# Graph network on one core: VectorE operands in PSUM, and list gathers that accumulate onto filled rows

**Profile.** The page is one execution under the profiler, slowest core; times in us unless marked ns, Lnnn a source line. Parts: engine busy times, 40 slices in busy tenths (PEclk is TensorE's granted clock), DMA queues, the critical chain, the costliest instruction groups (busy, mean ns, idle before and its releaser), DMA issues. The chain is left out here.

```text
span 6385.3 us, 82908 instructions
## 1 busy us (share of the span) xinstructions
PE 2251.2 (35%) x19219; PEld 1733.9 (27%) x19220; DVE 2946.7 (46%) x4993; ACT 965.2 (15%) x1397; POOL 3477.2 (54%) x3335
## 2 busy tenths in 40 slices
PE   2001212210000646777786456677496300000001
PEld 1001112110000424655565245556482100000000
DVE  9315677764534545756675233444344322222221
ACT  0201112210058011221221101111004100000000
POOL 0365777677720057657553367766100277777774
PEclk9999999999955668988898577888698755555555
DMA  9320000000068433222221233322309432222221
GB/s 412 116 30 11 5 5 6 6 4 3 5 212 307 165 64 65 61 57 59 55 55 31 48 38 46 49 47 46 136 2 367 166 50 51 54 53 53 49 50 35
DMA packets 360018, 490.75 MB, mean 77 GB/s; under 512 B 242303, under 2 KB 266112, under 8 KB 359936
## 3 DMA queue, kind: packets, MB, share of 16 engines
q0 software_dynamic: 118064, 135.36, 13.1%
q1 hardware_dynamic: 225072, 271.66, 12.7%
q10 hardware_dynamic: 16800, 82.74, 3.1%
HBM read 367.05 MB, written 122.44 MB: 77 GB/s over the span
## 5 line engine op out<-in xcount | busy, mean ns | idle before, releaser
L1717 POOL DMA_INDIRECT gathered<-TAB,gat_idx x1000 | 1190.1, 1190 | 319.0 <-issue 302.2
L874 POOL DMA_INDIRECT PAIR<-pair,pair_at x876 | 963.3, 1100 | 339.5 <-issue 339.2
L2214 POOL DMA_INDIRECT e_rows<-FEATURES,e_idx x876 | 840.9, 960 | 274.7 <-issue 266.3
L1744 PE MATMUL banks<-own_thirds,ident_b 128*128 128x468 bf16 (+1 forms) x1800 | 483.7, 381 | 572.6 <-DMA gathered<-TAB,gat_idx 506.6
L1795 PEld LDWEIGHTS banks<-at_z,ident 128*128 128x128 f32 x4900 | 616.6, 194 | 37.5 <-issue 30.9
L1795 PE MATMUL banks<-at_z,ident 128*128 128x156 f32 (+1 forms) x4900 | 617.0, 289 | 20.8 <-DVEq L1921 20.8
L2322 DVE TENSOR_TENSOR e_z<-e_rows,e_attr 128x512 f32 x116 | 80.3, 692 | 928.2 <-DMA e_rows<-FEATURES,e_idx 849.1
L802 PE MATMUL banks<-differs,ident_b 128*128 128x32 bf16 (+6 forms) x3642 | 191.9, 221 | 843.6 <-DVEq L746 843.6
L1937 ACT COPY at_z<-banks 128x468 f32<-128x468 f32 (+1 forms) x600 | 309.5, 528 | 1131.6 <-PE banks L1756 822.2
L2393 PE MATMUL banks<-ident,oxt 128*64 128x128 f32 x25 | 6.7, 419 | 1324.2 <-ACT oxt L2381 1324.2
L802 PEld LDWEIGHTS banks<-differs,ident_b 128*128 128x128 bf16 x3642 | 183.5, 119 | 849.2 <-issue 849.2
(11 more groups left out here) (408 smaller groups left out, 4530.5 us busy)
## 6 DMA issues: line engine op xcount, KB each, us to landing
PAIR<-fill ACTq DMA_DIRECT2D x25, 3200.0 KB, 34.7
rows<-PAIR SPq DMA_DIRECT2D x100, 800.0 KB
prow<-PAIR SPq DMA_DIRECT2D x25, 3200.0 KB
at_codes<-CODES SPq DMA_DIRECT2D x50, 768.0 KB
KEPT<-A SPq DMA_DIRECT2D x25, 800.0 KB, 14.6
A<-KEPT SPq DMA_DIRECT2D x25, 800.0 KB, 22.1
gathered<-TAB,gat_idx POOLq DMA_INDIRECT x1000
PAIR<-pair,pair_at POOLq DMA_INDIRECT x876
```

What stands on the lines that cost most here:

```text
L874: pool.indirect_dma_start(g["PAIR"], at, pair[:, k, c, :], None, bounds_check=OFF - 1, oob_is_err=False).then_inc(rest_out if j else first ...
L1717: pool.indirect_dma_start(G[:, b, c, :], None, left, at).then_inc(g_in[b], 16)
L1744: pe.matmul(out, g["ident_b"][:, :], row, start=(third == 0), stop=False, skip_group_check=True)
L2214: pool.indirect_dma_start(G[:, k, c, :], None, table, at).then_inc(g_in[q], 16)
```

**Starting point.**

| what | value |
|---|---|
| time, median of 3 | 6391.77 us (6391.4 to 6391.79) |
| time of the profiled execution | 6387.43 us |
| its span | 6385.3 us |
| busy share of GpSimd (POOL) | 54% |
| busy share of VectorE (DVE) | 46% |
| busy share of TensorE matmuls (PE) | 35% |
| busy share of ScalarE (ACT) | 15% |
| scatters of `scatter_pairs`, first to last start | 542.4 to 1808.1 us |
| list gathers of both attentions, first to last start | 2249.5 to 4462.9 us |

**Task.**

```python
def _gatv2_conv(x, src, dst, Wl, bl, Wr, br, att, bias, Hh, Cc):
    s, d = _add_self_loops(src, dst)
    xl = (x @ Wl + bl).reshape(N, Hh, Cc)
    xr = (x @ Wr + br).reshape(N, Hh, Cc)
    e = jax.nn.leaky_relu(xl[s] + xr[d], NEG_SLOPE)
    logits = jnp.einsum('ehc,hc->eh', e, att)
    m = jax.ops.segment_max(logits, d, num_segments=N)
    a = jnp.exp(logits - m[d])
    denom = jax.ops.segment_sum(a, d, num_segments=N)
    a = a / (denom[d] + 1e-16)
    out = jax.ops.segment_sum(xl[s] * a[:, :, None], d, num_segments=N)
    return out.reshape(N, Hh * Cc) + bias
...
incoming_norm = _segment_softmax(edge_attrs, to_, n)
outgoing_norm = _segment_softmax(edge_attrs, from_, n)
norm = jnp.sqrt(incoming_norm * outgoing_norm)
```

**Patch.** In `scatter_pairs` the keys, the weights, the running maximum (`new`), the list of lanes and the row of tile numbers that VectorE's long operations read as one operand are kept in a PSUM bank; small copies bring keys and weights there. In `attend` the attention row and the logits lie in PSUM. TensorE and ScalarE no longer touch the gathered rows on their way: ScalarE fills each gather buffer with copies of the destination's right row, the gathers accumulate onto them, and VectorE reads logits and weighted rows straight from the buffer. The logits of picked and of gathered rows are made in two parts. A gather buffer comes free when the rows have been weighted, and own rows are fetched two tiles ahead instead of one, after VectorE has seen the gathers of the present tile land.

```diff
+        beside = bank(g, 7)
+        keys_p, weights_p = beside[:, 0:S], beside[:, S:2 * S]
+        new = beside[:, 2 * S:4 * S].rearrange("p (c k) -> p c k", c=2)
+        left_p, tile_row = beside[:, 4 * S:4 * S + LW], beside[:, 4 * S + LW:4 * S + LW + LS]
...
+                    st.after(dve.tensor_copy(keys_p, a[:, 0, :]))
...
+                        sq.mark(dve.tensor_copy(weights_p, b[:, 1, :]))
                         dve.wait_ge(differs_free, n + 1)
-                        sq.after(dve.tensor_tensor(differs[:, :, :], free_bcast(a[:, 0, :], 0, S),
+                        sq.after(dve.tensor_tensor(differs[:, :, :], free_bcast(keys_p, 0, S),
                                                    free_bcast(b[:, 0, :], S, 0), ALU.not_equal))
...
-                                                          in1=free_bcast(b[:, 1, :], S, 0), op0=ALU.mult, op1=ALU.add))
+                                                          in1=free_bcast(weights_p, S, 0), op0=ALU.mult, op1=ALU.add))
...
-        lg = s.sb("lg", [P, NS, heads])
+        beside = g["banks"][:, 6:8, :].rearrange("p a n -> p (a n)")
+        lg = beside[:, 0:NS * heads].rearrange("p (k h) -> p k h", h=heads)
+        arow_p = beside[:, NS * heads:NS * heads + hc]
...
             def tile(t, b, i, last):
                 halves = list_halves(pool, g, t)
-                if not last:
-                    wait_count(pool, nid_in[1 - b], 16 * (i + 1 + b), g["pool_turns"])
-                    wait_count(pool, own_free, t + 1, g["pool_turns"])
-                    own_rows(1 - b)
                 wait_count(pool, idx_in[b], i * 16 + 16, g["pool_turns"])
-                wait_count(pool, g_free[b], i + 1, g["pool_turns"])
+                wait_count(pool, filled[b], i + 1, g["pool_turns"])
 
                 def gather(j):
                     for c in range(LH * j, LH * j + LH):
                         at = bass.IndirectOffsetOnAxis(ap=gi[:, b, c:c + 1], axis=0)
-                        pool.indirect_dma_start(G[:, b, c, :], None, left, at).then_inc(g_in[b], 16)
+                        pool.indirect_dma_start(G[:, b, c, :], None, left, at, compute_op=ALU.add)\
+                            .then_inc(g_in[b], 16)
...
                     with pool.Else():
-                        pool.memset(G[:, b, LH * j:LH * j + LH, 0:hc], 0.0).then_inc(blank[b], 1)
                         pool.memset(G[:, b, LH * j:LH * j + LH, hc:wd], -BIG).then_inc(blank[b], 1)
                 extras(pool, prev, nx, gather_extra)
                 pool.reg_mov(prev, extra_of(pool, g, t))
+                if not last:
+                    wait_count(pool, nid_in[b], 16 * (i + 2), g["pool_turns"])
+                    wait_count(pool, own_free, t + 1, g["pool_turns"])
+                    own_rows(b)
...
-                for k in range(nl):
-                    wait_count(pe, z_copied, t * (ng + nl) + ng + k + 1, g["pe_turns"])
-                    out = bank(g, k % ZB)[:, 0:gw * wd]
-                    own_first(out, b)
-                    mm = pe.matmul(out, g["ident"][:, :], G[:, b, k * gw:(k + 1) * gw, :].rearrange("p k w -> p (k w)"),
-                                   start=False, stop=True, skip_group_check=True)
-                    mm.then_inc(z_ready, 1)
...
+                def logits(some, lo, hi):
+                    st.after(dve.scalar_tensor_tensor(out=zt[:, lo:hi, :], in0=some[:, :, 0:hc], scalar=0.0,
+                                                      in1=free_bcast(arow_p, hi - lo, 0), op0=ALU.max, op1=ALU.mult))
+                    st.after(dve.tensor_reduce(lg[:, lo:hi, :], by_head(zt[:, lo:hi, :]), AX.X, ALU.add))
+                    st.after(dve.tensor_tensor(lg[:, lo:hi, :], lg[:, lo:hi, :], some[:, :, hc:wd], ALU.add))
...
+                logits(zb[:, 0:NZ], 0, NZ)
...
+                wait_count(dve, g_in[b], dve.snap(gathered[b], min_val=1, max_val=T * LB * 16), g["v_turns"])
+                wait_count(dve, blank[b], i * (LB // LH - 1) + LB // LH - 1, g["v_turns"])
+                dve.sem_inc(gi_free[b], 1)
                 dve.sem_inc(own_free, 1)
...
+                logits(Gb, NZ, NS)
...
+                st.mark(dve.tensor_tensor(by_head(zb[:, 0:NZ, :]), by_head(zb[:, 0:NZ, :]),
+                                          free_bcast(lg[:, 0:NZ, :], 0, chans), ALU.mult))
+                st.after(dve.tensor_tensor(by_head(zb[:, NZ:NS, :]), by_head(Gb), free_bcast(lg[:, NZ:NS, :], 0, chans),
+                                           ALU.mult))
+                dve.sem_inc(g_free[b], 1)
                 dve.sem_inc(wgt_ready, 1)
...
+            def fill(b, i):
+
+                wait_count(act, own_in[b], i * 16 + 16, g["act_turns"])
+                wait_count(act, g_free[b], i + 1, g["act_turns"])
+                act.copy(G[:, b, :, :], own[:, b, 1, :].unsqueeze(1).to_broadcast([P, LB, wd])).then_inc(filled[b], 1)
...
             def tile(t, b, i, last):
                 wait_count(act, ex_ready, t + 1, g["act_turns"])
-                act.activation(z[:, b, :, hc:wd], lg[:, :, :], ACT.Exp).then_inc(ex_done, 1)
+                act.activation(z[:, b, :, hc:wd], lg, ACT.Exp).then_inc(ex_done, 1)
+                act.activation(lg, lg, ACT.Exp).then_inc(ex_done, 1)
                 extras(act, prev, nx, extra_weights)
                 act.reg_mov(prev, extra_of(act, g, t))
                 if not last:
                     copy_picked(t + 1, 1 - b)
+                    fill(b, i + 1)
```

More of the change, by code:

```diff
@@ L564, in scatter_pairs @@
         acc = s.sb("acc", [P, 2, S])
-        new = s.sb("new", [P, 2, S])
+        beside = bank(g, 7)
+        keys_p, weights_p = beside[:, 0:S], beside[:, S:2 * S]
+        new = beside[:, 2 * S:4 * S].rearrange("p (c k) -> p c k", c=2)
+        left_p, tile_row = beside[:, 4 * S:4 * S + LW], beside[:, 4 * S + LW:4 * S + LW + LS]
         edges = s.sb("edges", [P, S])
@@ L580, in scatter_pairs @@
         first_out, rest_out = s.sem("first_out"), s.sem("rest_out")
-        tile_row = s.sb("tile_row", [P, LS])
         left = s.sb("lane_left", [P, LW])
@@ L603, in scatter_pairs @@
         block = ctx.enter_context(nc.Block())
-        T_STEPS, U_STEPS, Q_STEPS = 1, 13, 11
-        LANE_STEPS = 8 + 2 * (LW // 8)
+        T_STEPS, U_STEPS, Q_STEPS = 1, 14, 12
+        LANE_STEPS = 9 + 2 * (LW // 8)
         code_groups = -(-T // 4)
@@ L650, in take_lanes @@
                 ln.mark(dve.tensor_copy(left[:, :], key[:, bass.ds(t, 1), :].squeeze(1)))
+                ln.mark(dve.tensor_copy(left_p, key[:, bass.ds(t, 1), :].squeeze(1)))
                 ln.after(dve.tensor_tensor(same[:, :, :], free_bcast(high[:, bass.ds(t, 1), :].squeeze(1), LS, 0),
-                                           free_bcast(tile_row[:, :], 0, LW), ALU.is_equal))
-                ln.after(dve.tensor_tensor(masked[:, :, :], same[:, :, :], free_bcast(left[:, :], LS, 0), ALU.mult))
+                                           free_bcast(tile_row, 0, LW), ALU.is_equal))
+                ln.after(dve.tensor_tensor(masked[:, :, :], same[:, :, :], free_bcast(left_p, LS, 0), ALU.mult))
                 ln.after(dve.tensor_reduce(best[:, :], masked[:, :, :], AX.X, ALU.max))
@@ L715, in _ @@
             ln = Steps(dve, lane_steps)
-            ln.after(dve.tensor_copy(tile_row[:, :], g["iota_f"][:, 0:LS]))
+            ln.after(dve.tensor_copy(tile_row, g["iota_f"][:, 0:LS]))
             pairs = dve.alloc_register("v_pairs")
@@ L737, in _ @@
                     wait_count(dve, a_in, (base + r) * 16 + 16, g["v_turns"])
+                    st.after(dve.tensor_copy(keys_p, a[:, 0, :]))
+                    dve.sem_inc(g["v_turns"], 1)
                     with dve.Fori(0, rounds) as q:
@@ L1530, in block_column @@
                               skip_runtime_bounds_check_because="the tables are sized for it")
-NS = LS + LB + 1
+NZ = LS + 1
+NS = NZ + LB
 ZB = 4
@@ L1559, in attend @@
     gw = 3 if 6 * wd > 512 else 6
-    ng, nl = LS // gw, LB // gw
-    assert LS % gw == 0 and LB % gw == 0 and gw * wd <= 512 and ng % ZB == 0 and nl % ZB == 0
+    ng = LS // gw
+    assert LS % gw == 0 and gw * wd <= 512 and ng % ZB == 0 and NS * heads + hc <= 2 * 512
     with ExitStack() as ctx:
@@ L1591, in attend @@
                                                ("nid_in", "own_in", "idx_in", "g_in", "blank")]
-        gi_free, g_free = [[s.sem(f"{n}{b}") for b in range(2)] for n in ("gi_free", "g_free")]
+        gi_free, g_free, filled = [[s.sem(f"{n}{b}") for b in range(2)] for n in ("gi_free", "g_free", "filled")]
         own_free, own_split, pick_ready = s.sem("own_free"), s.sem("own_split"), s.sem("pick_ready")
@@ L1602, in attend @@
         block = ctx.enter_context(nc.Block())
-        O_STEPS, T_STEPS, E_STEPS, X_STEPS = 5, 11, 5, 13
+        O_STEPS, T_STEPS, E_STEPS, X_STEPS = 5, 13, 5, 13
         def tiles(eng, tile):
@@ L1700, in gather_extra @@
                     pool.indirect_dma_start(GX[:, c, :], None, left, at).then_inc(x_in, 16)
```

(70 more changed lines are left out.)

**Effect.** New time over old: 1.0173, so slower.

The changed kernel takes 6500.28 us (median of 4, 6498.64 to 6510.03) against 6391.78 us before: ratio 1.0173, 95% interval 1.0155 to 1.019. It is 108.5 us slower, clear of the scatter of the runs; as the difference is under 2%, it counts as "same" in the prediction's three classes.

A forecast was written before the change was run, and what follows sets the result against it. GpSimd, preparing one indirect DMA after another, was taken to bound scatter and gate attention. Savings of 85 us in scatter, 170 in the first layer and 90 in the second gave 6391.8 - 345 = about 6045 us, between 5890 and 6230 us.

The forecast's parts named there:

- The prediction's sum: Scatter and both attention layers: 85 + 170 + 90 = 345 us saved, with VectorE's own work about the same.
- rival: Attention's 1000 list gathers: accumulating at 1.6 us instead of 0.94 us each adds 660 us, about 6700 us; slower 0.11.
- a shorter wait in attention: VectorE's wait for copies of gathered rows, 290.2 and 253.5 us: 170 us saved in the first layer, 90 in the second.
- Scatter: Scatter stage: blocking costs the 876 scatters 105 us, nearly all of it on the path; 85 us taken as saved.
- Blocking by operands: VectorE operations with two large SBUF operands block GpSimd, 250 us in attention, 105 in scatter; PSUM operands end most.
- landing time: Attention: GpSimd fetches next own rows only once VectorE has seen gathers land, which limits the gain; no separate size given.

**Why the prediction was wrong.**

The main cause: a list gather that accumulates holds GpSimd 1.54 us, a plain one 0.945 us (medians of 1000 each), so 1000 of them add about 595 us to an engine that VectorE waits for in both attention layers (199.1 and 516.0 us in the changed kernel). Taking only the accumulation out of the changed kernel, so that the right row is missing from the gathered rows, brought it from 6500.3 to 6062.1 us; putting only the accumulation into the kernel before brought that from 6384.5 to 6768.4 us. The rest of the change, taken together, makes the kernel faster.

- **The step that failed.** The prediction's sum had no term for accumulating: it counted an accumulating gather like a plain one (0.94 us). It named the other case, 1.6 us each and about 6700 us in all, as a rival, and gave "same" a chance of 0.03 and "slower" one of 0.11. No row of the trace before had an accumulating DMA, so this was a term put at nothing without a measurement behind it, multiplied by 1000 on an engine that issues one DMA after another. Measured, a gather took 1.54 us, and accumulating cost 431 us of the kernel's time: it took the kernel from 322.4 us faster than its runs of before, with plain gathers, to 108.5 us slower. A range that leaves such a case out is too narrow: its upper end stood at 6230 us.
- **The rival's size.** The rival had the right mechanism and almost the right price, but added the whole 660 us to the time. Of the 586 us by which the gathers became longer (1555.8 us in all against 970.2 us for plain ones), about 120 us fell into time in which GpSimd had waited for VectorE ahead of the own rows (279.7 us with plain gathers, 159.7 us with accumulating ones).
- **The gain.** The prediction said 345 us from shorter gathers, shorter scatters and a shorter wait in attention. With plain gathers in the changed order, which leave out the addition of the right row, the kernel is 6384.5 - 6062.1 = 322 us faster. That the sum came so near is luck: in the first layer the prediction took 170 us and got 238, in the second 90 and got 51, in scatter 85 and got 44, and these misses cancel.
- **Scatter.** Its blocking did end: the 876 scatters took 98.8 us less on GpSimd (963.3 before, 864.5 after). But GpSimd's idle time ahead of them grew by 56.3 us (339.5 to 395.8), and 98.8 - 56.3 = 42.5 us, about the 42.4 us by which the last one starts earlier. The prediction took nearly all of it to lie on the path because GpSimd is "hardly ever idle" there. VectorE's waits for GpSimd to release the entries show better where GpSimd was the path. The first line is the kernel before, the second the changed one: total wait in us, and how often, of 38 times.

```profile
  POOLq L881: 141.4, 14
```

```profile
  POOLq L887: 86.1, 9
```

  So VectorE waited for GpSimd in 14 of 38 rounds and in 24 it did not. GpSimd's own stops of over 0.6 us, the first aside, grew from 8 with 39 us to 11 with 96 us, up to 13.4 us each; the profile names nothing that ended them, and that GpSimd had caught up and waited for VectorE's entries there is the likely reading. The wait that VectorE lost is 141.4 - 86.1 = 55 us; its own work up to the last of these rounds grew from 762.0 to 774.3 us, with the small copies to PSUM, and that leaves 43 us.
- **Blocking by operands.** The prediction took it that a gather is held while VectorE runs an operation with two large operands in SBUF, and that one operand in PSUM ends this. That was right. With the PSUM operands alone the plain gathers fell from 1190 to 961 ns each and the kernel from 6384.5 to 6197.1 us. The Trainium skill, on the page "SBUF — State Buffer", section "Who interferes with whom", says that a VectorE instruction with at most one SBUF input, outside the two-port modes, does not contend with GpSimd; this trace agrees, with 1.54 us for a gather beside a 3.90 us operation, the same as for its neighbours.
- **The new order.** The prediction feared that landing time would come onto GpSimd's path, since the next own rows are fetched only when VectorE has seen the tile's gathers land. It does: in the changed kernel such a fetch starts 3.80 us after the last gather has been issued. But the new order as a whole outweighs that: beside PSUM operands alone (6197.1 us) it takes 6062.1 us with plain gathers, 135 us less, most of it in the first layer (1111.9 against 994.9 us). How much of this comes from the filled buffers, from the direct read of the gathered rows and from leaving out the addition was not separated. How fast the right row could be added in some other way was not tried, so 6062 us is what the order allows without that addition.
- **Why the two layers part.** In the changed kernel the first layer is 64 us shorter than before and the second 215 us longer, although each has 500 gathers. Accumulating made the gathers 293 us longer in the first layer (486.4 to 779.8 us) and 292 us in the second (483.8 to 776.0 us), but cost 174 us of time in the first and 266 us in the second. In the first, VectorE's operations are twice as long; with plain gathers it waited only 28.4 us for them, and it was GpSimd that waited for VectorE ahead of the own rows. Longer gathers used up 102 us of that wait. In the second layer VectorE already waited 235.9 us for plain gathers, and there were 18 us to use up. GpSimd's fetches of own rows with plain gathers (first layer, second layer), then with accumulating ones:

```profile
L1701 POOL DMA_INDIRECT own<-TAB,nidc x26 | 24.7, 950 | 350.8 <-DVEq L1899 186.9 <-DMA nidc<-nid_i 147.9 <-issue 16.0
...
L1701 POOL DMA_INDIRECT own<-TAB,nidc x26 | 24.6, 946 | 182.2 <-DVEq L1899 92.8 <-DMA at_lacks<-LACKS 82.0 <-issue 7.3
```

```profile
L1701 POOL DMA_INDIRECT own<-TAB,nidc x26 | 25.5, 982 | 239.6 <-DMA nidc<-nid_i 148.7 <-DVEq L1899 84.8 <-issue 6.1
...
L1701 POOL DMA_INDIRECT own<-TAB,nidc x26 | 25.4, 978 | 163.0 <-DMA at_lacks<-LACKS 82.4 <-DVEq L1899 74.9 <-issue 5.8
```

  The rest of the change also gave the first layer more (238 us against 51), where blocking had been worse: its gathers took 650.6 us before, those of the second 539.4 us.
- **TensorE's clock is not it.** The granted clock of the profiled run, as a share of the full clock and a mean over the whole span, fell from 0.78 to 0.61. But runs of the changed kernel at 0.73 and 0.61 took 6498.6 and 6499.0 us, runs of the kernel before at 0.78 and 0.66 took 6384.4 and 6384.5 us, and with plain gathers the changed kernel took 6061.6 us at 0.62.

**What to carry to other kernels.**

Where one engine issues DMAs back to back, first ask what one DMA of the new kind costs that engine: a measurement of a single one would have shown the danger here, 0.6 us times 1000 against a forecast gain of 345 us. Moving one operand of VectorE's long operations to PSUM is worth trying where GpSimd issues indirect DMAs beside them: alone it gave 187 us here. And before counting saved engine time as saved time, look at who waited for that engine and how often: 99 us saved on a busy engine were 42 us of the kernel.

**What the runs showed of the hardware that was not expected.**

An accumulating indirect gather of 128 rows takes GpSimd 1.54 us (median) at rows of 624 and of 260 bytes alike, against 0.94 us for a plain one, and GpSimd's DMA queue then carries 104 packets more for each gather (222144 - 118144 over 1000 gathers in the same order) at the same 135.58 MB. That the time goes into preparing those further packets is likely, but not shown. The Trainium skill, on the page "DMA: Bandwidth & Descriptors", section "SWDGE vs HWDGE vs iDMA", names GpSimd's DMAs as the only ones that can accumulate; all accumulating gathers here are GpSimd's, and no run tried another engine.
A small memset of GpSimd that follows the gathers became longer too: 676 ns on average behind accumulating gathers, 140 ns behind plain ones in the same order.
